# Rotary attention with its score masks replaced by a minimum on VectorE, operand parts rewritten for wider reads, and tokens loaded batch by batch

## The chip, the cores and the metric

One Trainium2 chip, one core. The metric is the device time of one launch of the whole kernel in microseconds. Engines: TensorE (PE, with its weight loads PEld), VectorE (DVE), ScalarE (ACT), GpSimd (POOL), and SyncE (SP), which here only issues DMAs; each runs its own instructions in order and waits on semaphores.

## The reference

Eight residual blocks over tokens `x` of shape (8, 512, 128), each `x = x + block(layernorm(x))`: rotary attention, a linear mixture of experts, decay attention, the same experts again, grouped attention, gated experts, bilinear attention, gated experts again. The change touches the three softmax attentions, the load of `x`, and the loads of the router weights. The attention that loses its masks is the first:

```python
q, k, v = (proj(wq, bq), proj(wk, bk), proj(wv, bv))   # 16 heads of 8, then rotary on q and k
att = jnp.einsum('bhqd,bhkd->bhqk', q, k) * (1.0 / math.sqrt(d))
causal = jnp.tril(jnp.ones((T, T), dtype=bool))
att = jnp.where(causal, att, jnp.finfo(att.dtype).min)
att = jax.nn.softmax(att, axis=-1)
y = jnp.einsum('bhqk,bhkd->bhqd', att, v)
```

The grouped attention has 8 query heads of 32 on 2 key heads, a sigmoid-type gate and no causal mask; the bilinear one has 16 heads of 8 and no causal mask.

## The kernel before, in words

`build` runs one stage after another; each stage has a block per engine, and a barrier with cleared semaphores between stages. `stage_load` (lines 146 to 208) loads constants, then all of `x` in one DMA (L165), then the weights of the first attention, and normalises and turns the tokens of the 8 batches one after another: DVE statistics (L112 to L122), POOL's reciprocal root (L127), DVE's scaling (L133), PE's transposes (L141), ACT's copy (L208).

`stage_attention` (from line 401) serves all three attentions. **Stacks.** Each of q and k is projected into a tile of 128 rows (the key tile of the grouped attention has 64), split into three bf16 parts (high, middle, low; POOL L884 to L893, for the first batch L900 to L911 with casts by ACT at L819 and L821, or L815 in the bilinear case), and then laid out so that one bf16 matmul over up to 128 rows adds up six products of parts. The layout goes through DRAM. `stack` (L538 to L555) does for each tile, on SP's queue: wait for the parts, one write of all three parts to `scratch` (L545), a wait for that write (L550), and then one read for each lane and each of the six part numbers (L554), each into the 8 rows (16 heads of 8: rotary and bilinear, two lanes, so 12 reads a tile) or 32 rows (grouped, one lane, 6 reads a tile) of that part. Rotary and bilinear have two tiles a batch (k, q), the grouped attention three (k, q0, q1). Tiles follow one another in program order.

**Groups and steps.** A batch has 4 groups of heads. In the rotary case a group has 6 steps of two heads each: the key blocks 0, then 1 and 3 together, then 2, so that a step has 512 or 256 score columns per head. The body of a step on PE (L731 to L754) is: wait until ACT has emptied the single place of the score banks (L682), the masks (L686: a matmul of the identity with `mask_ji` that puts a large negative number above the diagonal, one for each head and key block, 16 in a group), the masks of a maximum unit two steps further on (L646), the score matmuls (L697), the maximum unit (L657), the value matmuls of the step two steps back (L712, after a wait for the exponentials, L705), and then a piece of other work that is dealt out to steps by `plan` (L350): projections for the next batch (L594, L599), transposes of outputs (L609), turned maxima (L669), and the end of the batch before (L617, L624, L141). ACT takes the exponentials (L831). DVE reduces the maximum units (L1015), splits the maxima (L1020, L1022), adds them to the q stack (L1029) and takes outputs (L1036, L1039), in the order of the steps. The grouped attention has 4 steps in a group, the bilinear one 8. The first unit of the next batch is computed two steps ahead of a group that is itself one ahead: in the grouped case at group 2, step 2, and PE waits there for the stacks of the next batch (L737).

**Starts.** At the start of a stage DVE clears the last chunk of the k stack (L1065) and POOL that of the q stack (L870), for both places, then POOL clears the maxima parts and fills v (L872) before it works on the first parts. SP then loads rows of minus one (L536) and runs `stack(0, 0)`; no unit can start before it has landed.

The expert stages load their router weights from DRAM as their first DMA (L1153, L1387), and PE's first matmuls wait for it (L1204, L1445).

## Time and profile before

| what | us |
|---|---|
| median of 3 runs | 4118.87 (4110.35 to 4133.62) |
| the profiled execution | 4106.42 |
| its span, first to last instruction | 4104.5 |
| PE busy | 3368.1 (82%) |
| DVE busy | 2959.0 (72%) |
| ACT busy | 2488.5 (61%) |
| POOL busy | 1895.6 (46%) |

The stages follow each other, so each must be read by itself: in the order of the span, the load (0 to 45), the rotary attention (45 to 555), experts (to 680), decay attention (to 2290), experts (to 2432), the grouped attention (2432 to 3010), gated experts (to 3294), the bilinear attention (3294 to 3830), gated experts (to 4104).

### The profile page before, as it was taken

What the parts mean: (1) busy time and instruction counts of PE and PEld (TensorE: products, weight loads), DVE (VectorE), ACT (ScalarE), POOL (GpSimd) and SP (SyncE); (2) the same over time, 40 slices, a digit from 0 to 9 for tenths busy, and PEclk for the clock granted to TensorE, in tenths of its full rate; (3) what the DMA queues carried; (4) which work ended last, traced back from release to release, by engine and by line L of the source; (5) the groups of instructions that cost most, each with busy time, mean ns of one, the idle gap of its engine ahead of it and who ended that gap; (6) DMA issues with size and microseconds to landing.
All of it is one profiled execution on the core that took longest, in us unless ns stands there. A gap on an engine that the chain in (4) does not pass through costs nothing. (4 is left out here: it accounts for less than half of the span.)

```text
span 4104.5 us, 70481 instructions
## 1 busy us (share of the span) xinstructions
PE 3368.1 (82%) x22255; PEld 2076.0 (51%) x22298; DVE 2959.0 (72%) x5482; ACT 2488.5 (61%) x4874; POOL 1895.6 (46%) x1783
## 2 busy tenths in 40 slices
PE   2888875899999999999999668999959648778596
PEld 1444464566666666666666653433347512222374
DVE  3777746899898989999999565667643458888433
ACT  1444434799999999999999432333324426666343
POOL 3222114677777777776766243333217531010175
PEclk9999987999999999999999788999969869999698
DMA  2222111011111111111111211212111222221113
GB/s 60 50 51 43 36 55 36 21 28 26 24 25 25 24 26 24 27 23 24 25 24 23 63 36 44 63 47 55 34 59 53 77 52 49 41 55 29 56 52 98
DMA packets 142768, 170.77 MB, mean 42 GB/s; under 512 B 21254, under 2 KB 104392, under 8 KB 142412
## 3 DMA queue, kind: packets, MB, share of 16 engines
q1 hardware_dynamic: 130908, 143.30, 14.5%
q0 software_dynamic: 9216, 18.89, 1.6%
q10 hardware_dynamic: 2304, 4.20, 0.3%
q8 instruction: 194, 3.18, 0.3%
q14 instruction: 146, 1.20, 0.1%
HBM read 86.89 MB, written 36.18 MB: 30 GB/s over the span
## 5 line engine op out<-in xcount | busy, mean ns | idle before, releaser
L831 ACT ACTIVATE probs<-score_bank 128x1024 f32<-128x1024 f32 (+1 forms) x576 | 563.6, 978 | 732.6 <-PE score_bank L697 730.4
L1015 DVE TENSOR_REDUCE maxima<-max_bank 128x2 f32<-128x1024 f32 (+2 forms) x576 | 668.2, 1163 | 323.3 <-PE max_bank L657 322.6
L2354 POOL TENSOR_TENSOR g<-knorm,e_tab 128x512 f32<-128x512 f32 (+3 forms) x512 | 447.7, 907 | 368.7 <-ACT knorm L2192 356.8
L712 PE MATMUL out_bank<-probs,v 128*32 128x256 f32 (+2 forms) x4352 | 416.4, 398 | 0.9 <-ACT probs L831 0.5
L1892 PE MATMUL proj_bank<-xT,pack 128*128 128x512 f32 x768 | 387.1, 613 | 21.4 <-issue 11.4
L697 PE MATMUL score_bank<-q,k 64*128 64x512 bf16 (+2 forms) x1504 | 297.7, 361 | 92.2 <-ACT probs L831 58.5
L657 PE MATMUL max_bank<-k,q 62*128 62x512 bf16 (+3 forms) x1525 | 309.1, 366 | 50.1 <-DMA q<-v_scratch 30.2
L1938 PE MATMUL y_bank<-v,pT 128*128 128x128 f32 x2560 | 319.6, 282 | 29.2 <-ACT scaled L2223 29.2
L1938 PEld LDWEIGHTS y_bank<-v,pT 128*128 128x128 f32 x2560 | 308.2, 198 | 31.8 <-issue 31.8
L1912 PE MATMUL s_bank<-k,q 128*128 128x512 f32 (+3 forms) x1024 | 299.2, 435 | 5.7 <-POOL q L2336 4.2
L2207 ACT ACTIVATE u<-u,neg_max 128x512 f32<-128x512 f32 (+3 forms) x512 | 281.5, 551 | 1.5
L127 POOL TENSOR_TENSOR rstd<-var_eps,minus_half 128x4 f32<-128x4 f32 x64 | 67.2, 1051 | 438.2 <-DVE var_eps L122 438.1
L2048 DVE SCALAR_TENSOR_TENSOR u<-s_bank,qnorm,vnu 128x512 f32<-128x512 f32 (+3 forms) x512 | 245.3, 541 | 0.0
L1912 PEld LDWEIGHTS s_bank<-k,q 128*128 128x128 f32 x1024 | 185.1, 191 | 110.4 <-issue 64.1
L697 PEld LDWEIGHTS score_bank<-q,k 64*128 64x128 bf16 (+1 forms) x1536 | 90.4, 95 | 281.0 <-issue 136.3
L884 POOL TENSOR_TENSOR parts<-turned 128x512 bf16<-128x512 f32 x35 | 44.4, 1270 | 374.8 <-DVE turned L972 374.8
L712 PEld LDWEIGHTS out_bank<-probs,v 128*32 128x32 f32 (+1 forms) x4352 | 104.4, 112 | 220.7 <-issue 214.3
L890 POOL TENSOR_TENSOR parts<-flat,parts 128x512 bf16<-128x512 f32 x51 | 59.3, 1163 | 332.6 <-ACT parts L815 328.7
L2061 DVE TENSOR_REDUCE neg_max<-u 128x1 f32<-128x512 f32 (+3 forms) x512 | 211.6, 474 | 0.1
L1653 DVE COPY xgT<-turn_bank 128x128 f32<-128x128 f32 x144 | 42.0, 292 | 234.0 <-PE turn_bank L1475 234.0
L1426 POOL DMA_INDIRECT xg<-token_rows,read_row x144 | 139.8, 971 | 145.8 <-DVE write_row L1641 102.5
L2055 DVE SCALAR_TENSOR_TENSOR u<-u,coef,l_tab 128x1280 f32<-128x1280 f32 x128 | 203.8, 1592 | 0.0
(298 smaller groups left out, 8118.3 us busy)
## 6 DMA issues: line engine op xcount, KB each, us to landing
swapped<-crossed SPq DMA_DIRECT2D x256, 128.0 KB, 2.3
q<-g_scratch SPq DMA_DIRECT2D x96, 128.0 KB, 3.0
xcur<-xT SPq DMA_DIRECT2D x37, 256.0 KB, 2.3
y_all<-expert_rows SPq DMA_DIRECT2D x32, 256.0 KB, 5.8
a_scratch<-parts SPq DMA_DIRECT2D x16, 384.0 KB, 2.4
k<-a_scratch SPq DMA_DIRECT2D x96, 64.0 KB
q<-a_scratch SPq DMA_DIRECT2D x96, 64.0 KB
g_scratch<-parts SPq DMA_DIRECT2D x16, 384.0 KB, 2.5
```

The source lines that it names most:

```text
L657: last = nc.tensor.matmul(bank[:, at:at + cols], q[rows, place, c, h // cfg.lanes, j * P:(j + 1) * P], k[rows, place, c, cfg.khead(h) // c ...
L697: last = nc.tensor.matmul(bank, k[rows, place, c, cfg.khead(h) // cfg.lanes, j * P:(j + 1) * P], q[rows, place, c, h // cfg.lanes, first * ...
L712: last = nc.tensor.matmul(out_bank[ST * r:ST * (r + 1), g % OP, low:high], v[:, place, j, cfg.khead(g * HG + r), :], probs[:, where, r % 2 ...
L831: nc.scalar.activation(probs[:, (g * NS + o) % SLOTS, :, 0:width], score_bank[:, o % SP_, :, 0:width], ACT.Exp, scale=cfg.scale).then_inc( ...
L1015: nc.vector.tensor_reduce(out, found, AX_X, ALU.max).then_inc(max_free, 1)
L1892: last = nc.tensor.matmul(out, pack[:, p, PACKED.index(what), :], core.xT[:, b * T:(b + 1) * T], start=True, stop=True)
L1912: last = nc.tensor.matmul(s_place(i), q[:, m % 2, i * P:(i + 1) * P], k[:, m % 4, 0:WIDTH[i]], start=True, stop=True)
L1938: last = nc.tensor.matmul(y_bank[:, i * P:(i + 1) * P], part(pT[:, m % 2], i)[:, j * P:(j + 1) * P], v[:, m % 4, j, :], start=(j == 0), st ...
L2048: nc.vector.scalar_tensor_tensor(part(u[:, m % 4], i), s_place(i), qnorm[:, m % 2, i:i + 1], vnu[:, parity(m), T - WIDTH[i]:T], ALU.add, A ...
L2061: nc.vector.tensor_reduce(neg_max[:, m % 4, i:i + 1], part(u[:, m % 4], i), AX_X, ALU.max, negate=True)\
L2207: nc.scalar.activation(here, here, ACT.Exp, bias=neg_max[:, m % 4, i:i + 1], accum_out=rowsum[:, m % 4, i:i + 1]).then_inc(S["exp_done"], 1)
L2354: last = nc.gpsimd.tensor_tensor(part(g[:, m % 2], i), knorm[:, 0:WIDTH[i]], part(e_tab[:, parity(m)], i), ALU.mult)
```

## The change

1. Rotary attention: the masks of the scores (L686) are gone. DVE makes a tile `bound` once (0 above the diagonal, 1e30 on and below it), and after the exponentials of a step it takes in place the minimum of each diagonal block of 2 heads by 128 columns with `bound` (`cut_off`): one instruction for a step with one key block, two for a step with two, 8 in a group. It stands in DVE's order at the head of the following step, before the reduction. The value matmuls wait for it instead of for ACT.
2. All three attentions: for each tile, six writes (one for each part number, already in stack order) in place of one, and one read for each lane and chunk: two a tile, of 48 rows (rotary, bilinear) or of 128 and 64 rows (grouped).
3. Starts: DVE clears both stacks, place 0 first and place 1 after the first parts are ready; POOL's clears of the other tiles stand behind the first parts; the rows of minus one of place 1 are loaded after `stack(0, 0)`.
4. `stage_load`: one DMA for each batch of `x`, statistics of a batch ahead of the scaling of the one before, loops written out.
5. Router weights are loaded in `stage_load`.

```diff
 def stage_load(core, ahead):
...
+            for b in range(B):
+                sp.dma_start(core.x[:, b * TB:(b + 1) * TB, :], d["x"][b].rearrange("(j p) c -> p j c", p=P)).then_inc(loaded[b], 16)
+                if b == 0:
+                    for dst, name in consts:
+                        sp.dma_start(dst[:, :], d[name]).then_inc(const_loaded, 16)
...
+            for b in range(B):
+                dve.wait_ge(loaded[b], 16)
                 chain.at(b * NORM_STEPS)
+                norm_stats(nc, dve, core, chain, b, places[b % 2]).then_inc(var_ready, 1)
+                if b > 0:
+                    apply(b - 1)
+            apply(B - 1)
...
                     rows = KW if what == "k" else P
-                    sp.dma_start(w["scratch"][place, t, :, 0:rows].rearrange("s p t -> p s t"), parts[0:rows, t])\
-                      .then_inc(parts_written[t], 16)
+                    out = stack_rows[place, t, 0:rows * len(Q_PARTS)].rearrange("(h s d) t -> s h d t", s=len(Q_PARTS), d=D)
+                    for number, part in enumerate(K_PARTS if what == "k" else Q_PARTS):
+                        sp.dma_start(out[number], parts[0:rows, t, part]).then_inc(parts_written[t], 16)
...
-                    for stack_rows, c, part, lane in copies(what):
-                        src = w["scratch"][place, t, part, 0:rows].rearrange("(h e d) t -> e d h t", e=cfg.lanes, d=D)[lane]
-                        sp.dma_start(stacks[stack_rows, place, c, at * heads:(at + 1) * heads], src)\
-                          .then_inc(stacks_ready[place], 16)
+                    back = stack_rows[place, t, 0:rows * len(Q_PARTS)].rearrange("(h e m) t -> e m h t", e=cfg.lanes, m=len(Q_PARTS) * D)
+                    for lane in range(cfg.lanes):
+                        for c, numbers in enumerate(cfg.chunk_parts):
+                            first, size = lane * cfg.lane, len(numbers) * D
+                            sp.dma_start(stacks[first:first + size, place, c, at * heads:(at + 1) * heads],
+                                         back[lane][numbers[0] * D:numbers[0] * D + size]).then_inc(stacks_ready[place], 16)
...
-                if cfg.causal:
-                    for r in pair:
-                        for j, first, at in cfg.segments(cut)[0]:
-                            nc.tensor.matmul(score_bank[:, o % SP_, r % 2, at:at + P], core.ident16[:, :], core.mask_ji[:, :],
-                                             start=(at == 0), stop=False, skip_group_check=True)
...
-                pe.wait_ge(exp_done, n * NS + (chunk // NP + 1) * NP)
+                pe.wait_ge(cut_done if cfg.causal else exp_done, n * NS + (chunk // NP + 1) * NP)
...
-            nc.gpsimd.memset(q[:, :, CH - 1], 0.0).then_inc(stacks_cleared, 1)
...
+            def cut_off(n, g, o):
+                dve.wait_ge(exp_done, n * NS + o + 1)
+                for j, first, at in cfg.segments(cfg.steps[o][0])[0]:
+                    here = probs[:, (g * NS + o) % SLOTS, :, at:at + P]
+                    last = nc.vector.tensor_tensor(here, here, bound[:, :].unsqueeze(1).to_broadcast([P, 2, P]), ALU.min)
+                last.then_inc(cut_done, 1)
...
+                        if cfg.causal and (g > 0 or o > 0 or epilogue):
+                            cut_off(n if o > 0 else n - 1, g if o > 0 else g - 1, (o - 1) % NS)
                         if ahead:
                             reduce(n + ahead[0], (g + ahead[0]) % 2, ahead[1])
...
+            for tile in (k, q):
+                nc.vector.memset(tile[:, 0, CH - 1], 0.0).then_inc(stacks_cleared, 1)
...
+            dve.wait_ge(parts_ready, TILES)
+            if cfg.causal:
+                nc.vector.tensor_scalar(bound[:, :], core.mask_ji[:, :], 0.0, 1e30, ALU.is_equal, ALU.mult).then_inc(bound_ready, 1)
+                dve.wait_ge(bound_ready, 1)
+            for tile in (k, q):
+                nc.vector.memset(tile[:, 1, CH - 1], 0.0).then_inc(stacks_cleared, 1)
```

## Rows read from the trace of the kernel before

**Rows 1.** Windows: stretch, length, busy PE, PEld, DVE, ACT, POOL; PEclk, DMA, GB/s
```profile
90.60:538.00 447.40, 366.52 (x4368) 190.95 (x4368) 331.08 (x520) 191.77 (x240) 90.14 (x77) 0.96 0.19 42
2466.50:2993.00 526.50, 488.45 (x2265) 199.09 (x2308) 346.69 (x507) 178.35 (x223) 165.18 (x127) 0.98 0.17 46
2466.00:2480.00 14.00, 7.33 (x17) 1.91 (x19) 5.28 (x6) 0.00 (x0) 1.41 (x1) 0.50 0.00 0
```

**Rows 2.** Timeline of one rotary group: start, us, engine, line, op [idle before it]
```profile
245.46 1.02 ACT L831 ACTIVATE probs<-score_bank 128x1024 f32<-128x1024 f32 x1 [0.90 <-PE score_bank L697]
...
246.53 0.40 PE L686 MATMUL score_bank<-mask_ji,ident 128*128 128x128 bf16 x4 [0.60 <-ACT probs L831]
246.77 0.39 PE L646 MATMUL max_bank<-mask_ij,ident 128*128 128x128 bf16 x4
...
254.65 0.74 DVE L1029 SCALAR_TENSOR_TENSOR q<-q,keep,spare_banks 128x512 bf16<-128x512 bf16 x1
...
256.72 1.02 ACT L831 ACTIVATE probs<-score_bank 128x1024 f32<-128x1024 f32 x1 [0.90 <-PE score_bank L697]
```

**Rows 3.** DVE groups of the whole span by form: count, busy us, mean ns
```profile
L1269 DVE TENSOR_TENSOR first<-first,share 128x256 f32<-128x256 f32 x2 | 0.8, 424 | 0.1
```

**Rows 4.** Timeline: a DVE instruction with two SBUF inputs beside POOL's, and alone
```profile
219.51 1.16 POOL L891 TENSOR_TENSOR rest<-flat,parts 128x512 f32<-128x512 f32 x1
...
219.65 1.11 DVE L1022 TENSOR_TENSOR max_parts<-maxima,max_parts 128x16 bf16<-128x16 f32 x1
...
250.75 0.23 DVE L1022 TENSOR_TENSOR max_parts<-maxima,max_parts 128x16 bf16<-128x16 f32 x1
```

**Rows 5.** Timeline of the load stage, and one issue row (KB, us to landing)
```profile
13.25 0.06 DVE L112 MEMSET pause<- 1x1 f32 x1 [13.25 <-DMA x<-in_x]
...
41.65 1.12 DVE L133 TENSOR_SCALAR xn<-x,mean_var,rstd 128x128 f32 x4 [1.13 <-POOL rstd L127]
...
44.07 0.59 ACT L208 COPY xT<-turn_bank 128x512 f32 x1 [1.79 <-PE turn_bank L141]
...
cos<-in_g_cos SPq DMA_DIRECT2D x1, 256.0 KB, 2.9
```

**Rows 6.** Timeline of the rotary start
```profile
45.26 6.93 POOL L870 MEMSET q<- 128x8192 bf16 x1 [3.64 <-POOLq L75]
...
49.57 3.58 DVE L1069 COPY vbias_cols<-vbias 128x128 f32<-128x128 f32 x1
...
66.89 4.12 SPq L554 DMA_DIRECT2D k<-a_scratch  x12
...
90.66 0.37 PE L646 MATMUL max_bank<-mask_ij,ident 128*128 128x128 bf16 x2 [25.44 <-DMA q<-a_scratch]
```

**Rows 7.** DMA packets at the rotary start (60 to 95), then the grouped (2446 to 2468)
```profile
DMA packets 2528, 2.36 MB, mean 67 GB/s; under 512 B 224, under 2 KB 2528, under 8 KB 2528
DMA packets 3216, 2.95 MB, mean 134 GB/s; under 512 B 336, under 2 KB 3216, under 8 KB 3216
```

**Rows 8.** Timeline of the bilinear start
```profile
3297.38 0.59 ACT L815 CAST parts<-spare_banks 128x512 bf16<-128x512 f32 x1
...
3305.34 1.14 POOL L890 TENSOR_TENSOR parts<-flat,parts 128x512 bf16<-128x512 f32 x1
```

**Rows 9.** Timeline of a grouped batch: SP's issues for the next batch, PE's step
```profile
2560.54 0.64 SPq L545 DMA_DIRECT2D g_scratch<-parts  x1
...
2569.63 0.38 SPq L545 DMA_DIRECT2D g_scratch<-parts  x1
...
2582.06 0.38 SPq L545 DMA_DIRECT2D g_scratch<-parts  x1
2584.61 2.78 SPq L554 DMA_DIRECT2D q<-g_scratch  x6
...
2593.60 1.03 PE L697 MATMUL score_bank<-q,k 128*128 128x512 bf16 x4
```

**Rows 10.** Waits of PE at a gated expert stage's start: us, times, longest
```profile
PE turn_bank L1447 <- DMA router<-in_h_router: 4.6, 1, 4.6
```

More of the change, by code:

```diff
@@ L148, in stage_load @@
     nc, d = core.nc, core.dram
-    loaded, const_loaded, ahead_loaded = core.sem("x_loaded"), core.sem("const_loaded"), core.sem("ahead_loaded")
-    made = core.sem("constants_made")
+    const_loaded, made, ahead_loaded = core.sem("const_loaded"), core.sem("constants_made"), core.sem("ahead_loaded")
+    loaded = [core.sem(f"x_loaded_{b}") for b in range(B)]
     chain = Count(core.sem("load_chain"))
@@ L189, in _ @@
+            apply(B - 1)
         @block.tensor
         def _(pe):
-            pe.sem_inc(turned, 1)
-            pe.wait_ge(const_loaded, 64)
-            with pe.Fori(0, B // 2) as i:
-                for u in range(2):
-                    b = i * 2 + u
-                    pe.wait_ge(xn_ready, b + 1)
-                    pe.wait_ge(taken, b + 1)
-                    norm_turn(nc, core, bank[:, u, :]).then_inc(turned, 1)
+            pe.wait_ge(const_loaded, 16 * len(consts))
+            for b in range(B):
+                pe.wait_ge(xn_ready, b + 1)
+                if b >= 2:
+                    pe.wait_ge(taken, b - 1)
+                norm_turn(nc, core, bank[:, b % 2, :], places[b % 2]).then_inc(turned, 1)
@@ L201, in _ @@
         @block.scalar
         def _(act):
-            act.sem_inc(taken, 1)
-            with act.Fori(0, B // 2) as i:
-                for u in range(2):
-                    b = i * 2 + u
-                    act.wait_ge(turned, b + 2)
-                    nc.scalar.copy(core.xT[:, ds(b * T, T)], bank[:, u, :]).then_inc(taken, 1)
+            for b in range(B):
+                act.wait_ge(turned, b + 1)
+                nc.scalar.copy(core.xT[:, b * T:(b + 1) * T], bank[:, b % 2, :]).then_inc(taken, 1)
@@ L468, in unit_at @@
         return (ahead, u) if prep or g + ahead < G else None
-    def copies(what):
-        out = []
-        for lane in range(cfg.lanes):
-            for c, numbers in enumerate(cfg.chunk_parts):
-                for k, number in enumerate(numbers):
-                    row = lane * cfg.lane + k * D
-                    out.append((slice(row, row + D), c, (Q_PARTS if what == "q" else K_PARTS)[number], lane))
-        return out
-    READS = len(copies("q")) * cfg.halves + len(copies("k"))
+    WRITES = 16 * len(Q_PARTS)
+    READS = cfg.lanes * cfg.chunks * len(cfg.tiles)
     with ExitStack() as ctx:
@@ L869, in _ @@
                 nc.gpsimd.memset(tile, value).then_inc(cleared, 1)
-            nc.gpsimd.memset(q[:, :, CH - 1], 0.0).then_inc(stacks_cleared, 1)
-            for tile, value in clears[WEIGHTS_CLEARED:]:
-                nc.gpsimd.memset(tile, value).then_inc(cleared, 1)
             def split(body, n, b, tile):
@@ L950, in _ @@
                 tile += bank_item(-1, n, 0, item, 0, tile)
+            for tile, value in clears[WEIGHTS_CLEARED:]:
+                nc.gpsimd.memset(tile, value).then_inc(cleared, 1)
             if cfg.bias:
```

112 lines of the change are left out of this document (64 added, 48 removed).

## Prediction

> **What bounds the kernel now.** I read the windows by stage first, since the stages run one after another and an average over the span says nothing. In the rotary attention PE is busy 367 of 447 us and DVE 331; in the grouped attention PE is busy 488 of 526 [rows 1]. So the grouped attention has no slack on PE: whatever PE waits there is added to the time. Then the timeline of one rotary group [rows 2]: its exponentials recur after 11.26 us (245.46 to 256.72), and PE starts the masks of a step just after ACT's exponentials end (246.48 to 246.53), so masks, scores and exponentials form a ring, with DVE full in the second half of a group (it ends a maximum at 255.39). Last the starts and SP's issues, where PE waits for a DMA: 25.4 us at the rotary start [rows 6].
>
> **Load.** All of x lands at 13.25, and the last copy ends at 44.66 [rows 5]; before each of the 8 scalings DVE waits 1.13 us for POOL. A DMA of 256 KB lands in 2.9 us [rows 5], so the first batch is there near 4. With statistics ahead of the scaling a batch costs DVE some 2.7 us in place of 3.7. That ends near 4 + 8 x 2.7 + 5 = 31: **-13** (-8 to -16, the short end if scaling and POOL's root disturb each other).
>
> **Rotary, what is saved.** Four masks take 0.24 us of PE's ring (246.53 to 246.77) [rows 2]; 16 a group are 0.9 us, 29 us over 32 groups. That is the gain if nothing else binds.
>
> **Rotary, what is added.** A minimum of 128x256 float32 has its nearest row at 0.424 us [rows 3]; queued back to back I take 0.35. Eight a group over the 31 groups of the stretch are 87 to 105 us, so DVE would have 418 to 436 us of work in a stretch that the masks alone would shorten to 419. DVE becomes the bound. By hand, with the end of the exponentials at 246.48 as zero: step 2 is quicker by the masks; DVE is through with the outputs at 2.85, the two minima of step 2 and the reduction and split end at 4.7, those of step 3 at 5.4. Step 4 on PE began at 3.85, but its value matmuls wait until 5.4; step 5 then starts at 6.35 instead of 5.9. DVE goes on: reduction, maximum, minimum, reduction, maximum to 9.4, the minimum of step 5 to 9.8, for which the value matmuls of the next step 0 wait; step 1 starts at 10.25 instead of 9.45, and the period is 11.95: 0.7 longer, 22 us over 32 groups. Behind those value matmuls PE has the turned maxima and the next scores queued, so ACT and DVE wait too.
>
> Beside this, DVE instructions with two SBUF inputs suffer from POOL's: the same L1022 takes 1.11 us while POOL makes parts, 0.23 alone [rows 4]. POOL works on parts some 12 us a batch, in which some six to nine minima fall; a few tenths each is 2.3 us a batch, 18 in all. The Trainium skill, SBUF — State Buffer, section "Who interferes with whom", has a rule for this: a DVE instruction with two SBUF inputs contends with a GpSimd instruction that reads SBUF. By that rule the trace's pair is no accident. Rotary: **+40** (-29 if DVE hides it all, +80 if each minimum of 0.424 us and its waits are paid in full).
>
> **Wider reads.** The small packets [rows 7] are the completion marks of the engines that a DMA ran on. At the rotary start 24 reads and 2 writes left 224: 24 x 8 + 2 x 16. At the grouped start 21 DMAs left 336: 21 x 16. So a transfer of 8 rows runs on 8 engines and one of 32 or more rows on 16. The new reads of 48 rows then run on 16. At the rotary start from the first key read (66.89) to the first unit (90.66) [rows 6] are 23.8 us; five more writes issued cost 2 us in each of two tiles, the reads fall from some 10 us a tile to 3 or 4: -10. Moving POOL's memset of 6.93 us, beside which DVE's copy of 128 columns took 3.58 [rows 6], brings -2.6. Rotary start **-13** (-3 to -15). DVE's second clears lie beside the DMAs; without that cover they would cost 3.5 us. At the bilinear start ACT has the key parts at 3297.97 but POOL comes to them at 3305.34 [rows 8]: -7.3, with the reads **-18** (-5 to -20).
>
> **Narrower writes.** On the DRAM side a write is now (heads, rows, 512). With 16 heads its outer count is 16; in the grouped attention it is 4 for a query tile and 2 for the key tile. I take the rows' count of engines for either side of a transfer: the cut has to divide both patterns. Then a grouped write of 128 KB has 32 packets on each of 4 engines. The trace shows no such pair, so the ends are: 16 engines (2 us of issues a tile, inside the slack below), or 4 and 2. One write of 384 KB over 16 engines, 24 packets each, is issued at 2582.06 and done at 2584.61 [rows 9]; by its data, some 1.1 us, a packet is 46 ns, and six writes are 192 packets on an engine, 8.8 us. The Trainium skill, DMA: Bandwidth & Descriptors, section "Why a DMA increments its semaphore by 16 and not by 1", gives the engines as the largest number up to 16 that divides the slowest dimension of both sides. That rule speaks against this change; by it the write has 4 engines, and the 8-row count agrees with it.
>
> Grouped start: three tiles in sequence, 8.8 - 1.1 us more each, less 3.5 of POOL's memset: **+20** (-4 to +25). In the steady state the old reads of the last tile are issued by 2587.4 and land near 2590, PE needs them at 2593.60 [rows 9]: slack 3. New: key parts ready 2560.5, written 2571.3, read issued 2572; q0 written 2584 (behind key reads), read issued 2585; q1, ready 2582, has its writes behind these reads and lands at 2599, its reads at 2604.3. PE waits 10.7 us at group 2, step 2, with ACT and DVE dry behind it; 7 batches, 75 us. Behind the wait at the grouped start the granted clock was 0.50, that is 1.2 GHz [rows 1]; I add 3 us a batch for a slower clock after each wait (0 to 8). **+95** (0 to +130). SP's own queue has no other work that this delays.
>
> **Routers.** A gated stage waits 4.6 us for its router [rows 10], a part of it for the barrier; four stages, two with a later wait for weights: **-8** (0 to -12).
>
> **Sum.** -13 + 40 - 13 - 18 + 20 + 95 - 8 = +103 against the profiled 4106.4: 4209. The median of the runs is 12.5 above that execution, so 4222.
>
> **Rivals.** (a) The writes run on 16 engines, the DRAM side does not count: grouped -4 and 0 in place of +20 and +95, the sum is -16, 4103. For it: no row shows a narrow side. (b) That, and DVE keeps up: then each batch saves its masks. -13 - 29 - 13 - 18 - 4 - 8 = -85: 4034, faster. Its place is the wait of the value matmuls at steps 4 and 0 of a rotary group; it decides where a minimum costs under some 0.2 us of DVE time. Against it: 0.424 [rows 3]. (c) Writes narrow, DVE keeps up: +34, 4153. (d) Writes narrow, and slow clock and collisions at their upper ends: +175, 4294. (e) That score masks are still made somewhere is excluded by the diff; that the minimum is a mere wait is too, since it rewrites the tile.
>
> **Numbers.** A measurement here tells 0.5% (21 us). Forecast 0.52, (c) 0.18, (a) 0.12, (b) 0.10, (d) 0.08. Faster by over 0.5%: (b) and part of (a), 0.14. Within: the rest of (a) and the lower part of (c), 0.16. Slower 0.70. The range takes in (c) and the middle of (a) below and (d) above: 4095 to 4300; (b) is left out.
>
> **What would show it.** In the profile after: PE waits for q reads of about 10 us once a batch in the grouped attention, at L657, and writes with few small packets (six grouped writes of a query tile leave 24); PE at the rotary value matmuls waiting for DVE, DVE over 90% busy there, a group of 12 us; minima of 0.35 to 0.45 us alone and up to 1.3 beside POOL; first units 13 and 18 us earlier. Wrong it is if grouped batches stay at 65 us, or if a rotary group takes 10.4.

## The result, and the profile after

The changed kernel takes **4254.42 us** (median of 4 runs, 4245.05 to 4258.19) against 4114.61 us of the kernel before in the same comparison (median of 4 runs): ratio **1.0323**, 95% interval 1.0291 to 1.0355. Forecast were 4222 us, in a range of 4095 to 4300. The profiled execution has a span of 4256.0 us against 4104.5, so the profiles differ by 151.5 us, and that is what the stages have to add up to.

I cut both spans at the same events: the first projection of each attention, its first maximum unit, and the first router matmul behind it. From each cut to the next, in us (the terms of the prediction beside it):

| stretch | before | after | difference | term |
|---|---|---|---|---|
| load, to the first rotary projection | 45.3 | 28.0 | -17.3 | -13 |
| rotary start, to the first unit | 45.4 | 37.7 | -7.7 | -13 |
| rotary, to the first router matmul | 467.4 | 532.5 | **+65.1** | +40 |
| experts, decay attention, experts | 1874.9 | 1897.8 | **+22.9** | 0 |
| grouped start | 33.9 | 53.0 | +19.1 | +20 |
| grouped, to the router matmul | 547.3 | 626.2 | **+78.9** | +95 |
| gated experts | 280.6 | 281.9 | +1.3 | 0 |
| bilinear start | 42.4 | 30.3 | -12.1 | -18 |
| bilinear, to the router matmul | 498.2 | 499.5 | +1.3 | 0 |
| gated experts | 269.1 | 269.0 | -0.1 | 0 |

The routers' term (-8) lies in the stretches that end or begin with a router matmul. Windows (stretch, length, busy PE, PEld, DVE, ACT, POOL, PEclk, DMA share, GB/s) show where to look. The first is the rotary attention before; the others are of the profile after: the rotary attention, the stretch from the first experts to the second, and the grouped attention:

```profile
90.70:558.10 467.40, 375.38 (x4465) 195.84 (x4465) 335.41 (x540) 196.77 (x247) 91.28 (x79) 0.95 0.18 40
65.70:597.80 532.10, 391.15 (x3952) 183.36 (x3952) 431.25 (x796) 196.58 (x247) 95.53 (x78) 0.84 0.21 46
598.24:2496.03 1897.79, 1669.46 (x9361) 1226.26 (x9361) 1611.83 (x3122) 1564.92 (x3413) 1201.24 (x1147) 0.94 0.11 29
2549.00:3174.70 625.70, 509.68 (x2297) 206.70 (x2338) 350.96 (x525) 181.04 (x226) 167.61 (x128) 0.91 0.16 50
```

The rotary attention issues 512 matmuls fewer and is 65 us longer; DVE is the engine that grew, and the granted clock fell from 0.95 to 0.84. In the grouped attention no engine has more instructions, and yet it takes 79 us longer. PE is busy for 14 us more (509.7 for 495.8), at a granted clock of 0.91 in place of 0.96 over the same cuts; the rest is waiting.

**The grouped wait.** PE's waits there (in all, times, longest), and one batch on SP's queue (start, us, queue, line, operation):

```profile
PE score_bank L710 <- DMA q<-stack_rows: 55.9, 6, 10.5
PE max_bank L675 <- DMA q<-stack_rows: 33.0, 1, 33.0
PE score_bank L710 <- DVE maxima L1037: 17.7, 38, 1.4
PE score_bank L710 <- issue: 13.8, 2, 13.6
```

```profile
2656.84 3.94 SPq L559 DMA_DIRECT2D stack_rows<-parts  x6
2667.28 1.04 SPq L569 DMA_DIRECT2D k<-stack_rows  x2
2668.45 4.50 SPq L559 DMA_DIRECT2D stack_rows<-parts  x6
2679.29 1.02 SPq L569 DMA_DIRECT2D q<-stack_rows  x2
2680.43 8.33 SPq L559 DMA_DIRECT2D stack_rows<-parts  x6
2695.30 1.02 SPq L569 DMA_DIRECT2D q<-stack_rows  x2
...
2700.58 1.88 PE L710 MATMUL score_bank<-q,k 128*128 128x512 bf16 x4 [10.51 <-DMA q<-stack_rows]
```

The wait of 33.0 is the one at the start, ahead of the first unit. Six waits at the scores (L710) are new, 9.3 us each in the mean, and a seventh, of 13.6 us, stands at the same line and place of the first batch under "issue": no releaser was found for it. From the first of six writes to the read that waits for them it takes 10.4 and 10.8 us, and 14.9 for the third tile, whose writes share the queue with the reads ahead of them; one write took 2.5 [rows 9]. The last read is issued at 2695.30, and PE, which wanted its data at 2690.07, stands still for 10.51 us; the four score matmuls behind the wait take 1.88 us at a granted clock of 0.50, the lower level, where they took 1.03 before [rows 9]. How many engines worked on the key tile's writes can be counted in the packets of just that stretch (2656.8 to 2667.2):

```profile
DMA packets 397, 0.41 MB, mean 39 GB/s; under 512 B 12, under 2 KB 396, under 8 KB 396
```

Twelve small packets for six writes: each ran on 2 engines. The 384 packets of 1 KB are 192 for each of these two, so at a packet each 47 ns they take some 9 us (46 ns was taken from [rows 9]). The next tile's stretch, 2668.4 to 2679.2, has 56 small packets; 32 are those of the two key reads on 16 engines, and 24 are left for six writes of the query tile, 4 engines each. The Trainium skill, DMA: Bandwidth & Descriptors, section "Why a DMA increments its semaphore by 16 and not by 1", names the largest number up to 16 that divides the slowest dimension of both sides: 2 for two key heads, 4 for four query heads. By that rule, the trace agrees.

**The rotary wait.** PE's waits over the rotary attention, and DVE's group of minima (line, engine, operation, names, forms, count, busy us, mean ns, idle before):

```profile
PE out_bank L725 <- DVE probs L1028: 63.0, 55, 3.5
PE spare_banks L155 <- DVE y L1061: 17.6, 6, 2.9
PE max_bank L664 <- DMA q<-stack_rows: 14.7, 2, 13.1
PE max_bank L664 <- DVE maxima L1037: 13.6, 23, 0.7
```

```profile
L1028 DVE TENSOR_TENSOR probs<-probs,bound 128x256 f32<-128x256 f32 x256 | 114.8, 469 | 3.0 <-ACT probs L846 3.0
```

The first wait is new, 63 us in all. The 14.7 us for a DMA are mostly the wait ahead of the first unit (13.1).

The loss is not spread evenly. A group without other work recurs after 11.60 us (the output copy of ACT starts at 246.52 and at 258.12), only 0.34 more than before [rows 2]. A batch has four such intervals between ACT's copies. Most is lost in the fourth, in which PE also finishes the batch before: 17.0 to 18.6 us before and 22.0 to 23.7 now, in six batches. The first interval of a batch comes next, 17.0 us where it was 13.6 to 15.1. From the first copy to the last the attention is 60 us longer: 33 of them lie in the fourth intervals, 19 in the first ones and 8 in the other two together. The timeline of a fourth interval (with the two copies named above ahead of it):

```profile
246.52 0.58 ACT L854 COPY out_T<-out_bank 128x512 f32<-128x512 f32 x1
...
258.12 0.58 ACT L854 COPY out_T<-out_bank 128x512 f32<-128x512 f32 x1
...
278.24 1.26 POOL L897 TENSOR_TENSOR flat<-turned 128x512 f32<-128x512 f32 x1
...
278.96 2.13 DVE L1028 TENSOR_TENSOR probs<-probs,bound 128x256 f32<-128x256 f32 x2
...
280.75 0.60 ACT L846 ACTIVATE probs<-score_bank 128x512 f32<-128x512 f32 x1
...
282.19 1.22 DVE L1044 TENSOR_TENSOR max_parts<-maxima,max_parts 128x16 bf16<-128x16 f32 x1
283.29 0.75 DVE L1028 TENSOR_TENSOR probs<-probs,bound 128x256 f32<-128x256 f32 x2
...
284.09 0.64 PE L725 MATMUL out_bank<-probs,v 128*32 128x256 f32 x8 [3.19 <-DVE probs L1028]
...
286.45 0.69 DVE L1003 TENSOR_TENSOR x<-spare_banks,x 128x512 f32 x1 [1.28 <-PE spare_banks L642]
...
288.39 0.60 ACT L846 ACTIVATE probs<-score_bank 128x512 f32<-128x512 f32 x1 [7.03 <-PE score_bank L710]
...
294.48 1.02 ACT L846 ACTIVATE probs<-score_bank 128x1024 f32<-128x1024 f32 x1 [5.49 <-PE score_bank L710]
```

While POOL makes the key parts of the next batch, two minima take 2.13 us in place of 0.75. The exponentials of the step at 280.75 were done at 281.35, but DVE comes to their minima at 283.29 only, behind a reduction and the split of the maxima, itself slowed (1.22 for 0.23 us). PE's value matmuls wait 3.19 us for them, the output projection stands behind those in PE's order, DVE's residual sum waits for the projection, and the next scores wait for all of it: ACT is idle for 7.03 us, then again for 5.49. This is one place, read step by step. No run moved POOL's work away from the minima, so what their meeting costs by itself is not shown.

### The profile page after: what moved, and what is told of

Read it like the earlier page. It is cut to its first block and busy times, and to the rows that moved or that the text cites. A ratio compares the mean times of both kernels' runs of the same rounds, so it can differ in the third digit from the quotient of the medians.

```text
span 4256.0 us, 69527 instructions
## 1 busy us (share of the span) xinstructions
PE 3412.7 (80%) x21743; PEld 2084.6 (49%) x21786; DVE 3064.5 (72%) x5748; ACT 2488.4 (58%) x4871; POOL 1880.8 (44%) x1780
## 5 line engine op out<-in xcount | busy, mean ns | idle before, releaser
L725 PE MATMUL out_bank<-probs,v 128*32 128x256 f32 (+2 forms) x4352 | 432.1, 413 | 65.1 <-DVE probs L1028 63.0
L710 PE MATMUL score_bank<-q,k 64*128 64x512 bf16 (+2 forms) x1504 | 309.5, 373 | 160.3 <-ACT probs L846 59.8
L675 PE MATMUL max_bank<-k,q 62*128 62x512 bf16 (+3 forms) x1525 | 321.9, 380 | 56.2 <-DMA q<-stack_rows 46.7
L710 PEld LDWEIGHTS score_bank<-q,k 64*128 64x128 bf16 (+1 forms) x1536 | 91.0, 96 | 357.5 <-issue 217.9
L896 POOL TENSOR_TENSOR parts<-turned 128x512 bf16<-128x512 f32 x35 | 45.4, 1298 | 413.4 <-DVE turned L986 413.4
```

The costliest lines, as they stand in the source:

```text
L675: last = nc.tensor.matmul(bank[:, at:at + cols], q[rows, place, c, h // cfg.lanes, j * P:(j + 1) * P], k[rows, place, c, cfg.khead(h) // c ...
L710: last = nc.tensor.matmul(bank, k[rows, place, c, cfg.khead(h) // cfg.lanes, j * P:(j + 1) * P], q[rows, place, c, h // cfg.lanes, first * ...
L725: last = nc.tensor.matmul(out_bank[ST * r:ST * (r + 1), g % OP, low:high], v[:, place, j, cfg.khead(g * HG + r), :], probs[:, where, r % 2 ...
```

## The experiments

Stretches are cut as in the table above. In the comparisons that follow the kernel before had medians of 4121.6 to 4124.5 us, in the first one 4114.6; so verdicts go by ratios within a comparison, and mechanisms by stretches. A stretch is read from one profiled execution. The rotary stretch of the kernel before took 467.4, 471.4 and 468.5 us in three of them, and 474.6 in a kernel that changes only the load, so differences of up to some 7 us between two kernels say nothing. The diffs are cut short, and against the changed kernel unless said otherwise.

### Masks back (e1_masks_back)

```diff
+                if cfg.causal:
+                    for r in pair:
+                        for j, first, at in cfg.segments(cut)[0]:
+                            nc.tensor.matmul(score_bank[:, o % SP_, r % 2, at:at + P], core.ident16[:, :], core.mask_ji[:, :],
...
-                pe.wait_ge(cut_done if cfg.causal else exp_done, n * NS + (chunk // NP + 1) * NP)
+                pe.wait_ge(exp_done, n * NS + (chunk // NP + 1) * NP)
...
-                            cut_off(n if o > 0 else n - 1, g if o > 0 else g - 1, (o - 1) % NS)
```

> The changed kernel with only the rotary score masks restored (PE's mask matmuls back, no minima on DVE); the six writes, the wide reads and all else stay. Compared stage by stage, the changed kernel lost 65 us from the first rotary unit to the first router matmul (467.4 before, 532.5 after) and 23 us in the experts and the decay attention behind it (1875.0 to 1897.8), where nothing was edited and only the granted clock was lower. Theory A: both are due to the minima, through PE's waits for DVE and the idle time that they bring. Then the rotary stretch is 462 to 467 us, the experts and the decay attention 1873 to 1880, and the kernel is at 4166 us (4150 to 4185). Rival B: the transfers (six writes a tile on SP's queue) cost the rotary attention too; then the rotary stretch stays above 485 us and the kernel above 4190. Rival C: the lower clock behind the rotary attention comes from elsewhere; then it is 1890 or more there with the rotary stretch at 465, and the kernel is at 4190.

Measured: 4213.24 us, ratio 1.0221 (1.0191 to 1.0251). Rotary stretch 476.8 us, experts to experts 1893.0, grouped as in the changed kernel (628.2). So 56 of the 65 us of the rotary stretch are due to the minima. The rest of theory A fell: the experts did not return to 1875, as rival C has it, and the stretch stays 9 us above 467.4. Of these 9 us, 5 may be a wait: PE stood 7.8 us for q reads at the scores, where it stood 2.7 before. The rest is no more than executions of an unedited rotary attention differ by. The kernel's time is above what theory A and rival C gave it (4166 and 4190 us), and rival B, which has it above 4190, fails by its stretch. The median fell by only 41 us, where the two profiles differ by 58.

### Grouped transfers back (e2_grouped_old), or wide (e3_grouped_wide_wrong)

The branch for the grouped attention that the first kernel puts back (the counts that its waits expect go back too):

```diff
+                    if cfg.gate:
+                        sp.dma_start(stack_rows[place, t, 0:3 * rows].rearrange("(s p) t -> p s t", s=3), parts[0:rows, t])
...
+                                src = stack_rows[place, t, part * rows:(part + 1) * rows].rearrange("(h d) t -> d h t", d=D)
+                                sp.dma_start(stacks[m * D:(m + 1) * D, place, c, at * heads:(at + 1) * heads], src)
```

> The changed kernel with the grouped attention's transfers as before (one write of three parts, six reads a tile); minima and all else stay. Theory A: the six grouped writes, on 4 and 2 engines, cost 19 us at the grouped start (33.9 before, 53.0 after) and 79 us behind it (547.3 to 626.3, batches 65.6 to 76.8 us). Then batches are 65.6 us again, no wait of PE for q reads is left in steady state, the start is 30 to 34 us, and the kernel is at 4156 us (4140 to 4170). Rival: part of the grouped loss is the clock that the rotary attention left low; then batches stay above 68 us and the kernel above 4180.

The other kernel keeps six writes and two reads, and changes only where a grouped write goes:

```diff
-                        sp.dma_start(out[number], parts[0:rows, t, part]).then_inc(parts_written[t], 16)
+                        dst = stack_rows[place, t, number * rows:(number + 1) * rows] if cfg.gate else out[number]
+                        sp.dma_start(dst, parts[0:rows, t, part]).then_inc(parts_written[t], 16)
```

> The changed kernel, but each of the six grouped writes goes to consecutive rows (outer count 128 or 64 in place of 4 or 2). Issues, bytes, packets and reads are the same, and the stacks of the grouped attention hold rows in another order, so its result is another one. Theory A (narrow writes): six writes leave 96 small packets and not 24, they land 1.5 us behind the last issue, 5 us after the first in place of 10 to 12, batches take 65.6 to 66.5 us, and the kernel is at 4165 us (4150 to 4180). Rival (the number of writes, six issues of 0.63 us each and six marks to wait for, is what delays): a tile's writes still take over 8 us, batches stay above 72 us and the kernel above 4220.

Measured: 4166.76 us, ratio 1.0099 (1.0065 to 1.0134), and 4166.11 us, ratio 1.0110 (1.0082 to 1.0138). The grouped starts are 32.4 and 33.4 us, the stretches 546.7 and 546.3, and in both kernels batches recur after 65.6 to 65.7 us from the third on, as in the kernel before (76.3 to 78.0 in the changed one). Six writes cost a batch no more than one if they are wide; the grouped start is 1 us longer with them. The key tile of the second kernel, SP's queue and the packets of the same stretch:

```profile
2565.77 3.67 SPq L560 DMA_DIRECT2D stack_rows<-parts  x6
2570.92 1.04 SPq L570 DMA_DIRECT2D k<-stack_rows  x2
```

```profile
DMA packets 481, 0.40 MB, mean 77 GB/s; under 512 B 96, under 2 KB 480, under 8 KB 480
```

The same six issues, the same 384 packets of data, but 96 marks (16 engines) in place of 12, and 5.15 us from the first write to the read in place of 10.4. This pair settles the grouped loss: it is the number of engines, not the number of writes. The grouped stretch was not slower for the low clock of the rotary attention ahead of it either: both kernels still have that clock there (0.86 and 0.85), and their grouped stretches are those of before.

### Both back (e4_both_back)

> Masks back in the rotary attention and the old transfers in the grouped attention; load by batches, clears, routers, and the six writes and wide reads of rotary and bilinear stay. If the two costs are independent the savings of the two runs add up: 4254 - 88 - 98 = 4068 us (4055 to 4085), 1.0 to 1.2% below the kernel before. Rival: in the kernel before, the parts that stay gain at their stage starts (17, 8, 12 us by the two profiles) but lose it in the steady state through more load on SP and the DMA engines; then it is at 4100 or above.

The two edits together, with the load, the starts, the routers and the wider reads of rotary and bilinear left in. Measured: 4103.66 us, ratio 0.9960 (0.9941 to 0.9978): faster than before by 0.4%, where some 1.1% were expected. The starts are shorter as before (28.2, 38.5, 32.4 and 29.8 us), the rotary stretch is 473.9 and the experts to experts 1900.2. The sum missed by 36 us, 25 of them by what it took for granted: that 1875 us is what the stretch of experts to experts takes. The time is the one that its rival named (4100 or above), but the rival's loss in the steady state is not there in the grouped and bilinear stretches (546.7 and 498.2 us), and in the rotary one it is within the spread.

### What a minimum costs: work, wait, neither (e5, e6, e12)

All three start from the kernel with grouped transfers as before and minima (rotary stretch 532.5 us). In the first, DVE writes its minima to a tile that nobody reads:

```diff
-                    last = nc.vector.tensor_tensor(here, here, bound[:, :].unsqueeze(1).to_broadcast([P, 2, P]), ALU.min)
+                    last = nc.vector.tensor_tensor(shadow[:, o % 2 * 2 + (at > 0)], here, bound[:, :].unsqueeze(1).to_broadcast([P, 2, P]), ALU.min)
...
-                pe.wait_ge(cut_done if cfg.causal else exp_done, n * NS + (chunk // NP + 1) * NP)
+                pe.wait_ge(exp_done, n * NS + (chunk // NP + 1) * NP)
```

Two waits that the diff leaves out are new: ACT waits for a minimum before it writes over the place that the minimum reads, and DVE for its minima of two steps back. So only PE is free of the minima here.

> e2 (minima in rotary, grouped transfers as before; 4167 us, rotary stretch from first unit to first router matmul 532.5 us), but DVE writes its minima into a tile of their own and the value matmuls wait for ACT's exponentials only. DVE's work is the same; the values above the diagonal are not cut, so the rotary attention's result is another one. Theory A: what costs is that the value matmuls wait for a minimum that stands behind reductions in DVE's order (63 us of such waits). Then the stretch falls to 440 to 470 us, below the 467.4 of before, and the kernel is at 4095 us (4080 to 4110). Rival B: DVE's load is the bound (81% busy); then PE waits for reductions instead, the stretch stays above 500 us and the kernel above 4130.

The second keeps order and waits and shrinks each minimum:

```diff
-                    here = probs[:, (g * NS + o) % SLOTS, :, at:at + P]
-                    last = nc.vector.tensor_tensor(here, here, bound[:, :].unsqueeze(1).to_broadcast([P, 2, P]), ALU.min)
+                    here = probs[:, (g * NS + o) % SLOTS, :, at:at + 2]
+                    last = nc.vector.tensor_tensor(here, here, bound[:, 0:2].unsqueeze(1).to_broadcast([P, 2, 2]), ALU.min)
```

> e2, but each minimum takes 2 columns of a block in place of 128: the same count of DVE instructions, order and waits, nearly none of the time (the mask is left out but for a corner, so the rotary result is another one). If the position in DVE's order is what costs (theory A), PE still waits at the value matmuls and the stretch stays at 500 to 530 us. If it is the 0.42 us of each minimum (3.6 us in a group of 12.6), on the path between the exponentials and the value matmuls and again ahead of the next reduction, the stretch falls to 440 to 470 and the kernel to 4095. I hold the second for more likely by now, 60 to 40, since each wait of PE is 1.2 us, about three minima.

The third has neither masks nor minima:

```diff
-                            cut_off(n if o > 0 else n - 1, g if o > 0 else g - 1, (o - 1) % NS)
...
-                pe.wait_ge(cut_done if cfg.causal else exp_done, n * NS + (chunk // NP + 1) * NP)
+                pe.wait_ge(exp_done, n * NS + (chunk // NP + 1) * NP)
```

> e4 (masks on PE, 4103.7 us, rotary stretch 473.9 us) with the score masks simply left out, and no minima: neither PE nor DVE cuts the upper triangle, so the rotary result is another one. It shows what taking 512 mask matmuls off PE is worth at best. By the term of the prediction it is 29 us: a stretch of 440 to 450 us and a kernel at 4075. Rival: with minima that cost 0.16 us each (e6) the stretch was 475.6, no better than with masks, since PE then waited for DVE; if DVE's reductions are the second bound close behind, the stretch stays at 458 to 470 and the kernel at 4090 to 4100. I hold the rival for more likely, 60 to 40.

| kernel | rotary stretch | us | ratio |
|---|---|---|---|
| neither (e12) | 462.2 | 4075.51 | 0.9893 (0.9868 to 0.9918) |
| masks on PE (e4) | 473.9 | 4103.66 | 0.9960 (0.9941 to 0.9978) |
| waits, minima of 4 columns (e6) | 475.6 | 4115.52 | 0.9978 (0.9962 to 0.9995) |
| work, no waits (e5) | 490.4 | 4134.97 | 1.0029 (1.0014 to 1.0044) |
| work and waits (e2) | 532.5 | 4166.76 | 1.0099 (1.0065 to 1.0134) |

Read down the stretch, one profile each: masks on PE cost 11.7 us; the wait without the work 13.4; the work without the wait 28.2; both together 70.3, so 29 us come only where the two meet. The whole kernels tell this differently. By their ratios the same four stand 28, 35, 56 and 85 us above "neither" (each some 12 to 18 us either way): there the masks cost more than twice as much, and work and wait add up to 91, with nothing left over for their meeting. Both ways agree on the order, and that work and wait together cost the most; how large each part is stays open, and so does whether the 29 us are real.

For the first two runs I was wrong in part. Neither theory of the first holds alone: 490 lies between its 470 and 500, though the kernel's 4135 us are what rival B named. The stretch of the second came out 6 us above its upper figure and the kernel 20 above, with PE still waiting 26.9 us for these tiny minima. The minima of e2 (count, ns least/median/most, first and last start) and PE's waits for them, then the same two lines of the second run:

```profile
L1040 DVE TENSOR_TENSOR probs<-probs,bound x256: 410/418/1497, 83.7 to 586.4; 128x256 f32<-128x256 f32 x128
PE out_bank L737 <- DVE probs L1040: 64.5, 60, 3.5
```

```profile
L1040 DVE TENSOR_TENSOR probs<-probs,bound x256: 148/156/1115, 82.5 to 528.6; 128x4 f32<-128x4 f32 x128
PE out_bank L737 <- DVE probs L1040: 26.9, 32, 1.6
```

In the last run each theory has one half: the stretch is the rival's (462.2 lies in its 458 to 470), the kernel's time that of the other theory (4075.5 for 4075, where the rival said 4090 to 4100). In the profiles 18 us of the difference to the kernel with masks lie in the stretch from experts to experts (1881.8 for 1900.2), where the two do not differ. But all four executions took 4068.6 to 4079.4 us, so it is not the luck of the profiled one, and why the kernel gains 28 us where its rotary stretch gains 12 stays open.

The fourth intervals of a batch (six of them, in the mean) go the same way: 17.2 us with neither, 18.1 with masks, 19.7 with the wait, 21.0 with the work, 22.4 with both. So the most expensive place of the period is paid for by DVE's work more than by PE's wait for it: without that wait PE stands 23.0 us, in seven waits, for DVE's residual sum instead. The windows over the rotary stretches show what the numbers hide, in this order: neither, the wait without the work, the work without the wait, both.

```profile
66.00:528.20 462.20, 357.38 (x3952) 168.43 (x3952) 333.37 (x540) 196.46 (x247) 91.11 (x78) 0.92 0.24 53
```

```profile
66.50:542.10 475.60, 359.46 (x3953) 168.63 (x3953) 359.59 (x796) 196.63 (x247) 91.21 (x79) 0.93 0.24 51
```

```profile
65.30:555.70 490.40, 368.13 (x3952) 172.04 (x3952) 427.50 (x796) 196.69 (x247) 95.61 (x79) 0.89 0.23 50
```

```profile
67.70:600.20 532.50, 387.20 (x3952) 181.72 (x3953) 430.88 (x796) 196.56 (x247) 95.53 (x79) 0.86 0.22 46
```

DVE (the third busy time) does the same 430 us in the last two, 87% of one stretch and 81% of the other: with the wait added it is less busy and the kernel slower, since each of the two engines now waits for the other. And PE needs 357, 359, 368 and 387 us for the same 3952 matmuls, as the granted clock goes from 0.92 down to 0.86. So the wait is paid twice: as 64.5 us of PE standing at the value matmuls, and as slower matmuls around it, 19 us more than with the work alone and 30 more than with neither.

### DVE's order (e11_reduce_first)

Against the kernel of e2, with minima and the grouped transfers of before:

```diff
+                            reduce(n + ahead[0], (g + ahead[0]) % 2, ahead[1])
                             cut_off(...)
-                            reduce(n + ahead[0], (g + ahead[0]) % 2, ahead[1])
```

> e2 (4167 us, rotary stretch 532.5 us), with DVE's reduction of a unit ahead of the minima of a step in place of behind them. Same instructions. Theory (DVE's order decides what each of two waits costs): a minimum then stands behind a reduction of 0.7 to 1.2 us that itself waits for PE's unit, the value matmuls wait longer at each of the three places in a group (1.2 us becomes 1.8 to 2.4), a group gets 1 to 2 us longer, the stretch 560 to 590 us, and the kernel is at 4195 to 4225. Rival: DVE is loaded so that the order does not matter, and the stretch stays within 10 us of 532.

Measured: 4310.58 us, ratio 1.0471 (1.0438 to 1.0503), rotary stretch 685.1 us. The direction was right, the size was not: +152.6 us where 28 to 58 were expected, 4.8 us a group. PE's waits over the stretch and its window:

```profile
PE out_bank L737 <- DVE probs L1040: 172.4, 95, 3.9
```

```profile
66.60:751.00 684.40, 462.31 (x3952) 208.30 (x3952) 425.74 (x796) 196.91 (x247) 95.13 (x78) 0.72 0.17 36
```

The expected longer waits are there, 172.4 us against 64.5. What was not in the expectation is the clock: at 0.72 in the mean (2.4 GHz is 1.0 and 1.2 GHz is 0.5), so over half of the stretch at the lower level, the same 3952 matmuls take 462 us, 75 more than with the other order. The changed kernel had its minima at the better of the two places.

### Less between the exponentials and the scores (e8_unit_masks_first)

Against the kernel with both edits back (e4):

```diff
+                        if ahead and cfg.causal:
+                            unit_masks(n + ahead[0], ahead[1])
                         score_places(n, o, maxima_at)
```

> e4 (4103.7 us), and in the rotary steps the masks of the maximum unit stand ahead of PE's wait for the exponentials in place of behind it. In e4 PE waits there for ACT 31 us in 51 waits while 0.4 us of mask matmuls stand between the exponentials and the next scores. Theory: the chain exponentials, score masks, scores, exponentials gets shorter by these 0.4 us; PE's idle time of 31 us goes down to 5 to 15 us, the rotary stretch from 474 to 450 to 462 us, the kernel to 4085 us (4070 to 4098). Rival: PE then waits for DVE to empty the maximum banks instead, and nothing changes (4098 to 4106).

Measured: 4102.59 us, ratio 0.9953 (0.9937 to 0.9968). PE's wait for ACT in the rotary attention fell from 31.4 to 18.6 us, the stretch only from 473.9 to 467.9, where 450 to 462 were expected. The theory holds in its direction and not in its size; by the median the kernel cannot be told from the one with both edits back, as the rival says, but PE's wait for DVE to empty the maximum banks, which the rival names, is 1.4 us in all. Of the other half of the 12.8 us, 4.7 turn up as waits for which no releaser was found (7.4 us in e4, 12.1 here); the rest stays open, and the 6 us of the stretch are hardly more than the spread. Against the kernel before it is faster by 0.5% (0.3 to 0.6), and so it **beats both** kernels with all of the reference computed, the changed one by far and the one before by little.

### The load alone, and the kernel before twice more (e9, e10)

The first of these is the kernel before with the new load stage and nothing else; the other two are the kernel before as it is.

> The kernel before with only the new load stage (tokens by batch, statistics ahead of the scaling; router loads stay where they were). By the profiles the load stage itself gets 16 to 17 us shorter. Theory A: the whole kernel gains that: 4107 us (4103 to 4111) against 4124 in the runs just made. Rival B: in all five profiles with the new load stage the experts and the decay attention behind the rotary attention, in which nothing is edited, took 1893 to 1901 us in place of 1875, at a lower granted clock. If that comes with the time at which the stages start, it is there in this kernel too, and the gain is 5 us or less (4117 or above).

Measured: 4118.81 us, ratio 0.9976 (0.9959 to 0.9992). Load and rotary start are 17.9 and 3.3 us shorter in its profile, the rotary stretch is 474.6 and the experts to experts 1900.0 us, and the median shows 6 us (by the ratio 10, between 3 and 17): rival B, it seemed. So the kernel before was profiled again.

> The kernel before, unchanged, profiled once more. Its profiled execution took 4106.4 us, while 29 executions of it have a median of 4124.5 (4108.6 to 4135.9). Eight profiles of changed kernels gave 1893 to 1912 us for experts, decay attention and experts in place of 1875, with more stretches of low granted clock. Theory A: that execution of before was a lucky one; then this profile has 1880 to 1905 us there and a span of 4110 to 4130. Rival B: the change brings the loss, by the time at which these stages start; then it is 1873 to 1878 us again.

> As the run ahead of it, once more, for the spread between executions of one kernel: by theory A the stretch of experts, decay attention and experts differs by 5 to 25 us between the three profiles of the kernel before, by rival B by 3 us at most.

Windows from the first router matmul to the grouped attention, of the first profile and of these two:

```profile
558.05:2432.97 1874.92, 1648.93 (x9360) 1206.80 (x9360) 1607.61 (x3122) 1566.15 (x3413) 1201.31 (x1147) 0.96 0.12 29
```

```profile
561.76:2459.85 1898.09, 1671.46 (x9360) 1228.38 (x9360) 1610.57 (x3122) 1566.32 (x3413) 1201.17 (x1147) 0.94 0.12 29
```

```profile
556.02:2440.79 1884.77, 1657.54 (x9361) 1214.17 (x9361) 1608.13 (x3122) 1565.94 (x3413) 1200.44 (x1147) 0.95 0.12 29
```

The same program takes 1874.9, 1898.1 and 1884.8 us over these stages, at granted clocks of 0.96, 0.94 and 0.95, and 4106.4, 4136.9 and 4114.7 us in all. Theory A holds: the profile on which the prediction rests was of one of the luckier executions, and the span of the first repeat, 4135.0 us, is even above the 4110 to 4130 that the theory gave. Whether the changed kernels are unluckier on the whole stays open: their eleven profiles have 1881.8 to 1911.8 us there, 1897.3 in the mean, against 1885.9 for these three.

## Why the prediction came out as it did

**The direction was right, the size 32 us low**: 4254.4 for 4222. The sum said +103; the medians differ by 139.8, the two profiled spans by 151.5. Two stretches missed low (rotary by 25 us, experts to experts by 23) and one high (grouped by 16), so that the total lies where it does is in part luck. The largest step, the narrow writes, was taken from a count of small packets and held: 4 and 2 engines, 10 us where 8.8 were worked out, PE's wait 9.3 us in the mean and 10.5 at most where 10.7 stood, seven times with the one that has no releaser (at L710, the scores; the text named L657, the unit behind them). **+95** came out at 79: a batch recurs some 11.2 us later (76.8 for 65.6) where 13.7 were charged, 10.7 and 3 for the clock. Both parts were a little high: the seven waits are 69.5 us, 9.9 each, and PE's busy time grew by 14 us, 2 a batch.

**The rotary term failed in its size, and partly in its step.** +40 was forecast, 65.1 came. "What is saved" was 29 us: leaving the masks out with nothing in their place made the stretch 11.7 us shorter (though the whole kernel 28), so the ring that got 0.9 us a group shorter was not the only bound. Right behind it stood PE's waits for DVE's maxima (12.7 us, where they were 0.8 with masks) and for reads of the stacks behind the start (13.5, where they were 8.0). "What is added" charged 0.35 us for a minimum; queued back to back two took 0.75, alone the median is 0.418, and beside POOL a pair took 2.13. The hand-made period, 11.95, is too long for a group without other work (11.60). What the text did not work through are the groups with other work: in the fourth interval of a batch the minima, slowed by POOL, stand ahead of a value matmul, a projection, a residual sum and the next scores in three queues, and this interval alone lost some 5 us a batch, the first one 2 to 3. The collisions were priced as DVE time (2.3 us a batch; measured 256 x (0.469 - 0.418) = 13 us in all, or 1.6 a batch) and not as a delay on a chain. And no clock was charged in the rotary attention: it fell from 0.95 to 0.84, and PE needed 391 us for matmuls that take 357 without masks and minima. Not all of that fall is due to PE's new waits: the clock was 0.92 with neither masks nor minima, and 0.89 with the minima's work and no wait for it. DVE was to be over 90% busy; it was 81%, as it waits too. The Trainium skill, SBUF — State Buffer, section "Who interferes with whom", says that DVE with two inputs from SBUF contends with GpSimd reading SBUF; with the pair of 2.13 us beside POOL and of 0.75 without it, the trace agrees.

**Load** -17.3 for -13, just outside its -8 to -16: a batch costs 2.44 us in steady state, not 2.7, and scaling and POOL's root do not disturb each other (a scaling takes 1.11 us beside the root and took 1.12 before). **Rotary start** -7.7 for -13: the parts are ready 2.8 us sooner (their write is issued 16.4 us after the stage's first DMA, where it was 19.2), and from the first key read to the first unit it takes 15.8 us where it took 23.8 [rows 6]. But the six writes of the key tile take 5.6 us from issue to read against 2.5, and the writes of the query tile, behind the key reads, 8.2 us as before:

```profile
44.36 3.83 SPq L559 DMA_DIRECT2D stack_rows<-parts  x6
...
49.95 0.85 SPq L569 DMA_DIRECT2D k<-stack_rows  x2
50.84 3.78 SPq L559 DMA_DIRECT2D stack_rows<-parts  x6
...
59.01 0.82 SPq L569 DMA_DIRECT2D q<-stack_rows  x2
```

The prediction charged 2 us a tile for them. **Bilinear start** -12.1 for -18: the parts are ready 6.2 us sooner, not 7.3, and its key writes take 5.9 us against 2.6. **Grouped start** +19.1 for +20. **Routers**: PE's wait fell from 3.42 to 1.30 and from 4.56 to 2.98 us, and likewise in the other two stages: -6.9 for -8. What is left of the wait is the barrier:

```profile
3175.26 5.05 PE L1480 MATMUL turn_bank<-router_h,xT 128*128 128x9 f32 x23 [2.98 <-PEq L76]
```

**A term was missing**: 22.9 us in the experts and the decay attention, where nothing was edited. The spread between executions of one kernel covers it. The median of the runs was set 12.5 us above the profiled execution, which is about right for the whole, but no stage was said to carry it. (In rival (d) the upper ends that it names, 40 us more in the rotary attention and 35 in the grouped one, give +178 and not +175.) Of the rivals, (b) put the point at which DVE keeps up at 0.2 us for a minimum: at 0.156 us the stretch was 475.6, no better than with masks, so, within the spread, that point lies lower still, if there is one.

## What to carry to other kernels

Before a DMA's pattern is changed, count the outermost dimension on both sides: six writes whose far side is cut into 2 heads ran on 2 engines and took twice as long as the same bytes in 64 rows (10.4 for 5.15 us to the read), and the small packets of a profile show it. Work moved from an engine with 80% of busy time to one with 72% helps only if its result is not awaited in the next step; cost it at the busiest place of the period, with what runs beside it there, and add the clock: here waits of PE of 64.5 and 172.4 us for DVE went with granted clocks of 0.86 and 0.72, where 0.92 was granted with neither masks nor minima. And profile the unchanged kernel more than once before differences of 20 us in untouched stages are given a cause.

## What was not expected of the hardware

The same two DVE instructions in the other order cost 152.6 us (532.5 to 685.1), more than all the minima's own time (115 us). Half of it is PE's matmuls, 75 us longer as the granted clock went from 0.86 to 0.72. The granted clock in stages that no edit touches differed between executions of one program by 0.02, and their time by 23 us. A minimum of 4 columns in each of 128 rows took 0.156 us and one of 256 columns 0.418, so on a straight line through the two, which is an estimate, some 0.15 us are paid whatever the size, and 8 minima a group cost 1.2 us before a single useful column.
